# Graph attention and expert layer: loops written out with constant waits, first gathers, seam and last chunk rearranged

**Trace summary.** One profiled execution on the slowest core, in us unless ns is written; L12 is line 12 of the kernel. 1 busy time (PEld: TensorE's weight loads), 2 busy tenths in 40 slices (PEclk: granted clock), 3 DMA queues, 4 the chain that ended last, 5 costly groups with the idle time before them and its releaser, 6 DMA issues. The chain is left out here.

```text
span 2921.5 us, 67682 instructions
## 1 busy us (share of the span) xinstructions
PE 2410.7 (83%) x13450; PEld 1733.0 (59%) x13450; DVE 2276.5 (78%) x9621; ACT 1768.1 (61%) x6003; POOL 1606.5 (55%) x1687
## 2 busy tenths in 40 slices
PE   7836778787878878787877888787878999999998
PEld 5625555565556556566555665565655666766666
DVE  5527888988888889898888899998875556565655
ACT  4527777777778777777777787877762212121221
POOL 7767777777777777777777777777710000000000
PEclk9968988888898988888988988888888999999999
DMA  9975656665666666665656666666631010111101
GB/s 327 383 248 162 173 171 173 168 171 168 173 170 173 171 171 172 167 175 167 175 166 170 173 171 173 168 174 167 173 78 56 29 44 32 40 38 35 44 29 39
DMA packets 247936, 427.70 MB, mean 146 GB/s; under 512 B 68973, under 2 KB 160621, under 8 KB 247853
## 3 DMA queue, kind: packets, MB, share of 16 engines
q0 software_dynamic: 79968, 228.77, 29.0%
q1 hardware_dynamic: 166534, 196.20, 20.7%
q10 hardware_dynamic: 1351, 1.95, 0.2%
HBM read 367.72 MB, written 59.03 MB: 146 GB/s over the span
## 5 line engine op out<-in xcount | busy, mean ns | idle before, releaser
L769 POOL DMA_INDIRECT rows<-table,idx x1547 | 1483.6, 959 | 484.3 <-issue 415.4
L861 PE MATMUL bank<-msg,oh 128*128 128x260 f32 x3332 | 870.8, 417 | 0.3 <-DVE xmv L1411 0.3
L861 PEld LDWEIGHTS bank<-msg,oh 128*128 128x128 f32 x3332 | 687.9, 210 | 209.6 <-DVE mv L1574 37.2
L1095 ACT ACTIVATE msg<-rows,we 128x65 f32<-128x65 f32 x1904 | 478.7, 334 | 0.4
L909 PE MATMUL bank<-ident_b,ohT 128*128 128x128 bf16 x1666 | 158.7, 268 | 308.4 <-DVE acc L1543 176.6
L1396 DVE TENSOR_TENSOR msg<-rows,bank 128x520 f32<-128x520 f32 x595 | 381.6, 678 | 0.6 <-DVEq L111 0.4
L1231 ACT ACTIVATE msg<-bank,b_sb 128x512 f32<-128x512 f32 (+1 forms) x200 | 134.4, 678 | 365.4 <-PE bank L969 347.6
L982 PE MATMUL bank<-rows,msg 128*128 128x256 f32 x1536 | 340.6, 378 | 0.0
L969 PE MATMUL bank<-rows 128*128 128x512 f32 x768 | 336.0, 595 | 2.7 <-DMA rows<-in_L_ffn_W 2.7
L909 PEld LDWEIGHTS bank<-ident_b,ohT 128*128 128x128 bf16 x1666 | 131.5, 122 | 325.8 <-ACT oh L1088 323.8
L982 PEld LDWEIGHTS bank<-rows,msg 128*128 128x128 f32 x1536 | 288.4, 189 | 51.4 <-issue 10.3
(11 more groups left out here) (223 smaller groups left out, 4038.8 us busy)
## 6 DMA issues: line engine op xcount, KB each, us to landing
dst_b<-dst SPq DMA_DIRECT2D x121, 448.0 KB
rows<-table,idx POOLq DMA_INDIRECT x1547
tab_w<-table SPq DMA_DIRECT2D x120, 134.5 KB
xe<-x_src SPq DMA_DIRECT2D x122, 128.0 KB
x_w<-in_x_rows SPq DMA_DIRECT2D x120, 128.0 KB
x_mid<-x_o SPq DMA_DIRECT2D x119, 128.0 KB
x_src<-rows SPq DMA_DIRECT2D x39, 384.0 KB, 7.2
table<-msg SPq DMA_DIRECT2D x50, 269.0 KB, 6.6
```

The costliest lines, as they stand in the source:

```text
L769: pool.indirect_dma_start(rows[:, slot, t, :], None, table, bass.IndirectOffsetOnAxis(ap=idx[slot][:, t:t + 1], axis=0), bounds_check=None ...
L861: mm = pe.matmul(psA, oh[:, of, t, :], msg[:, of, t, :], start=(t == 0), stop=(t == TILES - 1))
L1095: ins = act.activation(head_cols(msg[:, s, t, :])[:, h, :], head_cols(rows[:, at.slot(), t, 0:HC1])[:, h, :], ACT.Copy, scale=we[:, t, h:h ...
```

**Starting point.**

| | before |
|---|---|
| time, median of 3 | 2924.94 us (2922.75 to 2924.95) |
| span of the profiled execution | 2921.5 us |
| PE busy | 2410.7 us (83%) |
| DVE busy | 2276.5 us (78%) |
| ACT busy | 1768.1 us (61%) |
| POOL busy | 1606.5 us (55%) |
| HBM traffic | 427 MB, 146 GB/s |

**Computes.**

```python
def _layernorm(x, axis=-1, eps=1e-05):
    m = jnp.mean(x, axis=axis, keepdims=True)
    v = jnp.var(x, axis=axis, keepdims=True)
    return (x - m) / jnp.sqrt(v + eps)
...
    def _L0_gnn_ref(x, edge_index, W, att_src, att_dst, bias, ln_gamma, ln_beta):
        N, F_IN, H, C = (6250, 256, 4, 64)
...
        h = (x @ W).reshape(n, H, C)
        a_src = jnp.einsum('nhc,hc->nh', h, att_src)
        a_dst = jnp.einsum('nhc,hc->nh', h, att_dst)
        alpha = a_src[src] + a_dst[dst]
        alpha = jax.nn.leaky_relu(alpha, NEG_SLOPE)
        amax = jax.ops.segment_max(alpha, dst, num_segments=n)
        alpha = jnp.exp(alpha - amax[dst])
        asum = jax.ops.segment_sum(alpha, dst, num_segments=n)
        alpha = alpha / (asum[dst] + 1e-16)
        msg = alpha[:, :, None] * h[src]
        out = jax.ops.segment_sum(msg, dst, num_segments=n)
...
    def _L0_ffn_ref(x, Wr, br, W1, b1, W2, b2, gamma, beta):
...
        logits = jnp.mean(x, axis=1) @ Wr + br
        routing_weights = jax.nn.softmax(logits, axis=-1)
...
        top_w, top_i = jax.lax.top_k(rw_tok, K)
        top_w = jax.nn.softmax(top_w, axis=-1)
        h = jax.nn.gelu(jnp.einsum('nd,edf->enf', xf, W1) + b1[:, None, :], approximate=False)
        y = jnp.einsum('enf,efd->end', h, W2) + b2[:, None, :]
...
    x = x + _L0_gnn_ref(_layernorm(x, axis=-1), edge_index, ...)
    x = x + _L0_ffn_ref(_layernorm(x, axis=-1)[None], ...)[0]
```

**Change tried.**

- The loops over pairs and the rounds of chunks are written out: all but the last four steps of the sure ones have constants in their waits. `hold`, an instruction that only raises a semaphore beside a wait, is left out where the position is a constant.
- The first nine chunks' lists for the x gathers are loaded first and by themselves; seven memsets and the narrowing of dst to 16 bits go from GpSimd to VectorE; the x gathers may run 8 chunks ahead of the pairs rather than 2.
- The first four chunks' lists are loaded between the last pairs and not after them; the last x_src stores come ahead of the first windows; GpSimd waits before each of its first slots only for the x parts that lay in that slot; the stores of zeros to x_mid and the loads of the last layer norm's gamma and beta go behind the seam.
- The last chunk has 1044 edges, 9 tiles (LAST_TILES): GpSimd gathers those 9 and not 13, and messages and sums of tiles 10 to 13 are left out of it.
- The experts are picked by the scaled weights ahead of the second softmax.

```diff
...
+X_FIRST = 9
+X_AHEAD = 8
...
+    LAST_TILES = min(GATHERS, -(-(E - (chunks - 1) * CHUNK) // P))
+    LAST_ROWS = min(P, E - (chunks - 1) * CHUNK - (LAST_TILES - 1) * P)
+    LAST_LATE = LAST_TILES > EARLY
...
+    IDX_AT = range(SCHED_AT[2], SCHED_AT[2] + RING + 1)
...
-        def hold(eng, counted):
-
-            eng.sem_inc(counted, 1)
+        def hold(eng, counted, at=None):
+
+            if at is None or not isinstance(at.k, int):
+                eng.sem_inc(counted, 1)
...
+        def far_rounds(eng, total, step, long=False, left=0):
+            end = left * RING + 3
             with eng.If(total > SURE * RING + 3):
-                with eng.Fori(SURE, (STEPS - 3) // RING, WALK) as far:
-                    with eng.If(far * RING + 3 < total):
+                with eng.Fori(SURE - left, (STEPS - 3) // RING - left, WALK) as far:
+                    with eng.If(far * RING + end < total):
                         with nc.Fori(far, far + WALK, engines=[eng.engine], hint_back_edge=long) as k:
-                            with eng.If(k * RING + 3 < total):
+                            with eng.If(k * RING + end < total):
                                 four(k, step)
                         hold(eng, s_nested)
 
-        def walk(eng, total, step, long=False):
+        def walk(eng, total, step, long=False, **final):
+            early = eng.value_load(tot_i[0:1, 1:2], min_val=(SURE - 1) * RING + 3, max_val=STEPS - RING)
             for j in range(-4, 1):
                 step(At(0, RING, j), -j, 5)
-            with nc.Fori(0, SURE, engines=[eng.engine], hint_back_edge=long) as k:
-                four(k, step)
-            hold(eng, s_nested)
-            far_rounds(eng, total, step, long)
+            for n in range(1, (SURE - 1) * RING + 1):
+                step(At(0, RING, n), -2, 5)
+            far_rounds(eng, total, step, long, left=1)
+            for j in range(RING):
+                step(At(early // RING, RING, j + 1), -2, 5, **(final if j == RING - 1 else {}))
...
         def pair_ahead(c):
-            return (c - 2) * PAIRS // chunks
+            return (c - X_AHEAD) * PAIRS // chunks
 
         def stage(c):
-            c %= x_ring * X_BATCH
+            c = (c + x_turn * X_BATCH) % (x_ring * X_BATCH)
             return (c // X_SLOT + 1) * slot_size + c % X_SLOT * D
+
+        def parts_of(slot):
+
+            return [len(x_parts) - x_ring + (slot - 1) * slot_parts + j for j in range(slot_parts)]
...
-        def stored_x(eng):
-
-            eng.wait_ge(s_xdone, 1)
-            hold(eng, s_nested)
+        def x_taken(eng):
+
+            for i in range(len(x_parts) - x_ring, len(x_parts)):
+                eng.wait_ge(s_xrow[i % x_ring], 16 * sum(p.stop - p.start for p in x_parts[i % x_ring::x_ring]))
+                hold(eng, s_nested)
+
+        def x_left(eng, parts):
+
+            for i in parts:
+                eng.wait_ge(s_xsrc[i % x_ring], 16 * (i // x_ring + 1))
...
-            for i, v in enumerate((f_gamma, f_beta)):
-                sp.dma_start(f_aff[:, i, :], row(v).to_broadcast([P, D])).then_inc(s_fwr, 16)
...
-            pairs(SCHED_AT[1], PAIRS // PAIR_RING * PAIR_RING)
+            pairs(SCHED_AT[1], IDX_AT[0])
             total = steps_to_run(sp)
             for j in range(RING):
+                pairs(IDX_AT[j], IDX_AT[j + 1])
                 c = sp.value_load(step_tab[0:1, 1, j:j + 1], min_val=0, max_val=chunks - 1)
                 sp.dma_start(idx[j][:, :], src_t[bass.ds(c * P, P), :]).then_inc(s_idx[j], 16)
+            pairs(IDX_AT[RING], PAIRS // PAIR_RING * PAIR_RING)
             for at in each_pair(PAIRS // PAIR_RING * PAIR_RING, PAIRS):
                 pair(at, False)
             store_pair(each_pair(PAIRS - 1, PAIRS)[0], 0)
+            for i, p in enumerate(x_parts):
+                if pair_ahead(p.stop - 1) + X_LAG >= PAIRS:
+                    store_x(i)
             sp.wait_ge(s_dst16, 16)
             hold(sp, s_sp_held)
             for j in range(2):
                 load_dst(j, sp.value_load(step_tab[0:1, 1, j:j + 1], min_val=0, max_val=chunks - 1))
+            x_left(sp, range(len(x_parts) - x_ring, len(x_parts)))
+            load_x(0, sp.value_load(step_tab[0:1, 1, 0:1], min_val=0, max_val=chunks - 1))
             for j in range(PAIR_RING):
                 sp.wait_ge(s_tab[j], 16 * (len(range(j, PAIRS, PAIR_RING)) + 1))
                 sp.wait_ge(s_x[j], 16 * len(range(j, LOADED, PAIR_RING)))
-            sp.wait_ge(s_pad, 16 * len(pads))
-            for j in range(RING):
-                load_window(At(0, RING, 0), j)
-            for i, p in enumerate(x_parts):
-                if pair_ahead(p.stop - 1) + X_LAG >= PAIRS:
-                    store_x(i)
-            for j in range(x_ring):
-                sp.wait_ge(s_xsrc[j], 16 * len(x_parts[j::x_ring]))
-            sp.sem_inc(s_xdone, 1)
-            load_x(0, sp.value_load(step_tab[0:1, 1, 0:1], min_val=0, max_val=chunks - 1))
-            walk(sp, total, step)
+
+            def loop_step(at, lo, hi):
+                step(at, lo, hi)
+                if lo >= 1:
+                    load_window(At(0, RING, 0), RING - lo)
+                if lo == 1:
+                    for i, v in enumerate((f_gamma, f_beta)):
+                        sp.dma_start(f_aff[:, i, :], row(v).to_broadcast([P, D])).then_inc(s_fwr, 16)
+                    for r, n in pads:
+                        sp.dma_start(x_mid[r:r + n, :], zeros[0:n, :]).then_inc(s_pad, 16)
+                if lo == 0:
+                    sp.wait_ge(s_pad, 16 * len(pads))
+                    hold(sp, s_sp_held, at)
+
+            walk(sp, total, loop_step)
...
+            pool.memset(turn[:, :], 0.0).then_inc(s_const, 1)
+            pool.wait_ge(s_const, 6)
             pool.affine_select(out=ident[:, :], in_=ident[:, :], compare_op=ALU.not_equal, fill=1.0, base=0,
                                pattern=[[-1, P]], channel_multiplier=1).then_inc(s_const, 1)
-            pool.memset(row_out[:, :, :, :], 1.0).then_inc(s_pool, 1)
-            pool.memset(newseg[:, :, :], 1.0).then_inc(s_pool, 1)
-            pool.memset(acc[:, :], 1.0).then_inc(s_pool, 1)
-            pool.memset(carry[:, :], 0.0).then_inc(s_pool, 1)
-            pool.memset(mask[:, :], 0.0).then_inc(s_pool, 1)
-            pool.memset(x_o[:, :, :], 0.0).then_inc(s_pool, 1)
-            pool.memset(turn[:, :], 0.0)
-            pool.memset(rows[:, :, GATHERS, :], 1.0).then_inc(s_pool, 1)
...
-                if c > 1:
+                if c >= X_AHEAD:
                     p1_pe.wait(pool, "T*", each_pair(pair_ahead(c), PAIRS)[0])
                 pool.indirect_dma_start(flat_rows[:, bass.ds(stage(c), D)], None, x,
                                         bass.IndirectOffsetOnAxis(ap=x_idx[:, c * TILES + GATHERS:(c + 1) * TILES], axis=0),
                                         bounds_check=None, oob_is_err=False).then_inc(s_xrow[i % x_ring], 16)
 
             pool.wait_ge(s_xidx, 16)
-            for c in range(chunks // 3):
+            for c in range(X_FIRST):
                 gather_x(c)
-            pool.wait_ge(s_wide, 16)
-            pool.tensor_scalar(narrow, wide, float(TOP16), None, ALU.min).then_inc(s_narrow, 1)
-            for c in range(chunks // 3, chunks):
+            pool.wait_ge(s_xrest, 16)
+            for c in range(X_FIRST, chunks):
...
-            def gather(at, lo, hi, repeated=False, cell=0):
+            def gather(at, lo, hi, repeated=False, cell=0, tiles=GATHERS):
 
                 slot = at.slot(1)
                 if not among(lo, hi)[3]:
                     return
-                if at.off + 1 == 1:
-                    stored_x(pool)
+                if 1 <= at.off + 1 < RING:
+                    x_left(pool, parts_of(at.off + 1))
                 pool.wait_ge(s_idx[slot], at.landed(1, 1))
-                hold(pool, s_granted)
+                hold(pool, s_granted, at)
                 first_row = lo == 1
                 if not first_row:
                     act2.wait(pool, "msgs", at, -3)
-                    hold(pool, s_granted)
+                    hold(pool, s_granted, at)
...
+                    if t < tiles:
+                        n = LAST_ROWS if tiles < GATHERS and t == tiles - 1 else P
+                        pool.indirect_dma_start(rows[0:n, slot, t, :], None, table,
+                                                bass.IndirectOffsetOnAxis(ap=idx[slot][0:n, t:t + 1], axis=0),
+                                                bounds_check=None, oob_is_err=False).then_inc(s_rows[slot], 16)
...
-            gather(behind(total)[0], -2, 1, repeated=True, cell=3)
+            gather(behind(total)[0], -2, 1, repeated=True, cell=3, tiles=LAST_TILES)
...
-                with pe.Fori(begin // PAIR_RING, end // PAIR_RING) as k:
-                    for j in range(PAIR_RING):
-                        pair(At(k, PAIR_RING, j), True)
+                for at in each_pair(begin, end):
```

(107 more changed lines are left out.)

47 lines of the change are left out of this document (23 added, 24 removed).

**After the run.** Run time went down by 0.66%.

| | before | after |
|---|---|---|
| time, median (lowest to highest) | 2924.94 us (2922.75 to 2926.02) | 2906.07 us (2905.02 to 2908.28) |
| ratio, 95% interval | | 0.9934 (0.9922 to 0.9946) |
| span of the profiled execution | 2921.5 us | 2906.5 us |
| instructions in it | 67682 | 54150 |
| POOL from the first to the last table gather (starts) | 174.15 to 2133.95, 1959.8 us | 174.57 to 2123.25, 1948.7 us |

What follows compares the result with a forecast made beforehand. The prediction took GpSimd to bound the kernel from the first table gather to the last. Its terms, 4.5 + 6.1 + 5.0 + 4 = 19.6 us off the measured 2924.9, gave 2905 us, range 2892 to 2917.

Steps and rivals of the forecast that it cites:

- A gather every 1.25 us whatever the other engines do: From first to last table gather: 1547 gathers at 1.25 us, 1934 us left alone; fewer instructions and constant waits worth about 0.
- The first table gather 4 to 5 us earlier: Start of the gathers: four list loads (3.88 us) no longer ahead of the last table stores, some traffic leaves phase 1; 4.5 us summed.
- GpSimd's own earlier start: Before the table gathers: GpSimd's 5.67 us wait for lists; starting earlier only keeps its x gathers from becoming the later.
- The gap of 6.1 us gone: Before the gather at 196.48: the 6.38 us wait on late x_src stores shrinks to the usual 0.30, saving 6.1 us.
- Four gathers fewer, 5.0 us: Length of the run of table gathers: four gathers fewer save 5.0 us.
- About 4 us behind the train: After the last table gather: the last chunk's late messages and the earlier pick of experts, about 4 us, the least certain term.
- The rival: In the 119 steps: fetching written-out code costs some 2 us each, perhaps 0.4 us net, giving 2953 us; chance of slower 0.05.

**Why the prediction was right.**

The measured 18.9 us are three things on one train. GpSimd issues 1547 gathers of table rows one by one, 1.25 us apart (1.26 in the mean), and the other engines wait for them; the kernel got faster because a gap of 6.4 us in that train was closed, four gathers were dropped from its end, and the work behind it got shorter. Averaged over all kernels that share a part: from the first gather to the last it is 1959.7 us with the gap and 13 gathers in the last chunk (two kernels) and 1947.0 us without the gap and with 9 (five kernels), 12.7 us less; from the last gather to the end it is 787.6 us before (one profile) and 782.4 us in the mean of six kernels with the new end, 5.2 us less (785.6 and 786.6 us in two kernels that had the old end back, but for the pick of experts); the first gather comes at 173.4 us with the old phase 1 (two kernels) and at 173.4 us with the new one (four kernels). 12.7 + 5.2 + 0 = 17.9 us, of 18.9 measured (15.8 to 22.8 by the ratio's interval).

Point by point:

- A gather every 1.25 us whatever the other engines do, so that fewer instructions are worth nothing: right, and shown. With the loops rolled up again and every extra semaphore increment back the kernel took 2906.57 us, the ratio 0.9939 for 0.9934, and the train was 1948.7 us in both. Written out, VectorE is busy 13 us less in 1700, and the train is no shorter for it.
- The first table gather 4 to 5 us earlier, as the four list loads, 3.88 us of SyncE's queue, no longer hold up the last table stores: wrong, and it is the step that failed. The first gather came at 174.57 us for 174.15, and at 173.4 us in the mean with the old and with the new phase 1. The saving was there where it was looked for: from TensorE's last pair to the first gather it is 5.2 us in the mean of the four kernels with the new phase 1, and 9.6 in the two with the old, 4.4 us less. But the pairs now end at 168.2 us in the mean and not at 163.8, and the forecast put that at nothing. By their end 60.2 MB have moved where it was 58.7 (38 x_src stores issued for 35), and the DMA engines have little room for more: from 25 to 150 us they move 369 to 397 GB/s at a busy share of 1.02 to 1.04 in both kernels. Ahead of the first gather 61.6 MB move in either kernel, and 3.7 MB of stores added there moved it by 5.7 to 6.9 us. With all the start's edits undone at once, the block of list loads among them, the kernel still saved 18.1 us; with only them kept it saved 2.3 us (-0.3 to 5.0), the earlier pick of experts included. Which of these edits makes the pairs end later, no run tells.
- GpSimd's own earlier start only keeping its x gathers from ending later than the table: right in that it brings nothing, and it wasn't even needed. GpSimd waits 13.2 us for the table now, and 7.0 us with the old start.
- The gap of 6.1 us gone, as GpSimd's second step of gathers no longer waits for x_src stores that are issued late: right. With that order alone put back (the windows loaded first, then the stores, GpSimd waiting for all of them) the gap was there again, 7.3 us, and the saving was 14.9 us for 19.3.
- Four gathers fewer, 5.0 us: on the train, right by count; for the end, an upper limit that is not reached. With all 13 back, ScalarE waits 4.49 us for the last chunk's rows; with 9 it waits for nothing, so at most 4.5 us arrive. The times show 1.2 us and the profiled executions 2.0 us, with an uncertainty larger than either.
- About 4 us behind the train, from late messages and the earlier pick of experts: the size was right (4.3 us in the profiled pair, 5.2 in the mean), the reason mostly wrong. With the late messages and sums back the end stayed at 782.3 us. Two other edits did it, which the forecast didn't name. TensorE now runs the last chunk's first ten sums ahead of the carry (what goes over from the chunk before) and not behind it, so that ScalarE's copy of the sums, acc, no longer waits 3.3 to 4.9 us for TensorE. And the place where the engines leave one piece of code for another, 2.6 to 3.4 us of idle "issue" on ScalarE, moved from behind the last gather, where nothing hides it, to four steps ahead of the end, where the step still has slack against the gathers: ScalarE's wait ahead of asrc, its first work on a chunk's gathered rows, falls from 3.06 us to 0.45 at the next step. With the end put back as a whole 6.7 of 19.3 us were lost, and of these 5.5 on top of the four gathers and the late messages. The earlier pick shows in TensorE's idle before the first expert matmul, which fell from 2.7 to 1.8 us.
- The rival, that fetching the written-out code costs every step some 2 us and uses up the slack: no sign. In 1700 us of written-out steps the longest idle that "issue" ends is 0.6 us. The one stall of that kind stands at the change of code. "Runtime: NRT & Kernel Launch" in the Trainium skill, section "Instruction fetch mechanics", says that instructions are prefetched in sequence and a taken branch outside the window stalls; the trace agrees in having 2.6 to 3.4 us at such a place, though it names no cause for it (in eight of the ten kernels; in the other two ScalarE idles there for 3.0 and 3.7 us, ended by TensorE). The same section gives this as a reason to unroll; here the rolled loop showed 0.3 us of idle per round of four steps on ScalarE and cost nothing.

The sum came out at 2905 us for 2906.07 by luck in its parts: a term of 4.5 us that did not arrive was made up for by smaller ones: a train that gave 12.7 where 11.1 were counted, within the drift of its pace between executions, an end that gave 5.2 where 4 were, and some 1 us that no row assigns. What stays open is that 1 us, and how the end's saving splits between the order of the sums and the place of the code change: only intervals in the traces (2.6 and 2.4 us in the kernel with the old end) tell them apart, and no run undid one without the other. Nor do the parts add up: undone singly, the order at the seam, the end, the loops and the start cost 4.4, 6.7, 1.5 and 1.2 us, 13.8 in all, and the first three undone together cost 17.0. Each figure is uncertain by some 5 us, so this may be noise.

**What to carry to other kernels.**

Find the one train that everybody waits for and price only what moves its start, its gaps, its length and what follows; thousands of instructions saved beside it bought nothing. Before crediting a wait that ends with a DMA to what stood ahead of it in a queue, look at when the work that feeds that DMA ends, and compare the bytes moved up to that point in both kernels: where the DMA engines are full, what is brought forward pushes the rest back, and a wait made shorter behind that stretch can be lost inside it. And where a pipeline drains, slack disappears: a stall or a long run of matmuls that is hidden at every other step costs most of its length in the last ones.

**What the runs showed of the hardware.**

- A gather of 128 table rows holds POOL for 0.94 to 0.95 us and the next starts 0.30 us later, also across the start of a step, with waits for four semaphores, and with or without three extra semaphore increments. "Perfetto Trace Analysis" in the Trainium skill, section "DMA Instruction — SWDGE (GPSIMD)", says that the profiled span of such a DMA is the writing of its descriptors and not the moving of data; the trace agrees: where ScalarE waits for the last rows it reads them 6.3 to 7.0 us after the last gather starts (6.6 us in the kernel before).
- The same pacing drifts between executions: from the first to the last gather, gaps taken out, the mean distance was 1.261 to 1.266 us, up to 7 us over 1546 gathers. So one profile doesn't resolve a change of 3 us in such a kernel.
- The same narrowing of 128x1666 int32 to int16 took 4.44 us on GpSimd and 1.00 us on VectorE; the largest memset (128x2152 f32) took 1.9 us on both.
- Up to the first table gather the DMA engines moved 351 to 360 GB/s in the mean, 387 to 393 GB/s between 60 and 120 us, and with 3.7 MB of stores added 362 in the mean.
